# Recommendation network with split fp32r weights: splits, feature order, last layer 3 and weight loads rearranged

### Which function is being tuned?

```python
fm = emb_table[jnp.arange(N_CAT)[None, :], cat_idx]
h = relu(dense_x @ Wd1 + bd1)
h = relu(h @ Wd2 + bd2)
dense = relu(h @ Wdf + bdf)
Z = jnp.concatenate([fm, dense[:, None, :]], axis=1)      # 27 vectors of 128
S = jnp.einsum('bie,bje->bij', Z, Z)
x = jnp.concatenate([S[:, iu, ju], dense], axis=-1)       # 351 + 128
x = relu(x @ Wt1 + bt1)                                   # 1024
x = relu(x @ Wt2 + bt2)                                   # 1024
x = relu(x @ Wt3 + bt3)                                   # 512
x = relu(x @ Wt4 + bt4)                                   # 256
return sigmoid(x @ Wo + bo)
```

### What was edited?

- Weights: the splits 0 to 6 still make their second rounded copy in PSUM (`MID_SPLITS` is 7); the splits 7 to 10 are now made as those of layer 3 were, by one rounding into SBUF and one subtraction from it. Some splits stand later in the orders of ScalarE and VectorE, and layer 2 of tile 0 waits for each chunk of w2 when it comes to it, where layer 1 waited for all of them before its first turn.
- Loads: from the fifth split on, the load of a chunk of w1 or w2 is issued when the one before it has landed, not the one before that.
- Features: the tables are made the same for the first three tiles, so that VectorE's copies for the groups 1 and 3 stand elsewhere among the low parts of the activations; `dense_products(6)` of the start goes behind the last grams; at the end of each tile `transpose_features(t + 1, 7)` goes ahead of `turn(t, 4)`.
- Last tile: layer 3 is done in column halves of 256 (48 products in place of 24), the first half's turn goes among the products of the second, and the second half's turn goes into the middle of layer 4.

```diff
--- before.py
+++ after.py
@@ -47,11 +47,11 @@
 
 
 PRODUCTS_1, PRODUCTS_2, PRODUCTS_3 = 6 * PAIR_CHUNKS, 6 * M1, 3 * M2
-FEATURES_1 = [{8: [0]}, {2: [0], 17: [1]}, {2: [0], 17: [1]}, {}]
-FEATURES_2 = [{2: [1], 20: [2], 32: [3]}, {16: [2], 26: [3], 46: [4]}, {16: [2], 26: [3], 46: [4]}, {}]
-FEATURES_3 = [{2: [4], 16: [5]}, {10: [5]}, {10: [5]}, {}]
-GRAMS_2 = [{8: 0, 38: 1}, {4: 0, 32: 1}, {4: 0, 32: 1}, {}]
-GRAMS_3 = [{22: 2}, {16: 2}, {16: 2}, {}]
+FEATURES_1 = [{6: [0]}] * 3 + [{}]
+FEATURES_2 = [{3: [1], 18: [2], 28: [3], 46: [4]}] * 3 + [{}]
+FEATURES_3 = [{10: [5]}] * 3 + [{}]
+GRAMS_2 = [{10: 0, 34: 1}] * 3 + [{}]
+GRAMS_3 = [{16: 2}] * 3 + [{}]
 FIRST_COLUMNS = 2 * SET_BLOCKS
 
 
@@ -59,9 +59,10 @@
 TURN_2 = PRODUCTS_2 // 2 + 6
 TURN_2B = 6
 TURNS = 5
+LAST_TURN = 7
 
 SPLITS = [("w2", 0), ("w2", 1), ("w2", 2), ("w1", 0), ("w1", 1), ("w1", 2)] + [("w2", k) for k in range(3, M1)] + [("w3", k) for k in range(0, M2, 2)]
-MID_SPLITS = PAIR_CHUNKS + M1
+MID_SPLITS, SPLITS_12 = 7, PAIR_CHUNKS + M1
 SPLITS_1 = 1 + SPLITS.index(("w1", 2))
 
 COLS = {}
@@ -274,15 +275,15 @@
             sp.dma_start(w1d[:], wt1[PAIRS:PAIRS + E, :]).then_inc(w1d_in, 16)
             load_to_split(1)
             sp.dma_start(bt1[:], bass.AP(tensor=rows_in.tensor, offset=rows_in.offset + ROW1, ap=[[0, P], [1, TOP[1]]])).then_inc(bt1_in, 16)
-            for n in range(2, MID_SPLITS):
-                sp.wait_ge(w_in[n - 2], 16)
+            for n in range(2, SPLITS_12):
+                sp.wait_ge(w_in[n - (2 if n < 5 else 1)], 16)
                 load_to_split(n)
             sp.wait_ge(gathered[0][NG - 1], 16 * GROUP_BLOCKS[NG - 1])
             sp.dma_start(bc[:], bass.AP(tensor=rows_in.tensor, offset=rows_in.offset, ap=[[0, P], [1, N_ROWS]])).then_inc(rows_sem, 16)
-            for n in range(MID_SPLITS, len(SPLITS)):
-                if n == MID_SPLITS + 1:
+            for n in range(SPLITS_12, len(SPLITS)):
+                if n == SPLITS_12 + 1:
                     sp.wait_ge(rows_sem, 16)
-                elif n > MID_SPLITS + 1:
+                elif n > SPLITS_12 + 1:
                     sp.wait_ge(w_in[n - 2], 16)
                 load_to_split(n)
             sp.wait_ge(w_in[len(SPLITS) - 1], 16)
@@ -432,6 +433,8 @@
                     if n == TURN_2:
                         turn(t, 2)
                     h, k, part = n // (3 * M1), n % (3 * M1) // 3, n % 3
+                    if t == 0 and h == 0 and part == 0:
+                        pe.wait_ge(w_lo, 1 + SPLITS.index(("w2", k)))
                     cols = slice(h * HALF2, (h + 1) * HALF2)
                     if h == 0 and k % 4 == 0 and part == 0:
                         pe.wait_ge(a1_hi, 2 * t + k // 4 + 1)
@@ -462,6 +465,33 @@
                     last = pe.matmul(mp[:, 0, :], a[:, k, :], w[:, k, :], start=(n == 0), stop=(n == PRODUCTS_3 - 1))
                 last.then_inc(l3_ready, 1)
 
+            def last_layer_3(t):
+
+                for half in range(2):
+                    for h in range(2):
+                        for n in range(PRODUCTS_3 // 2):
+                            if half == 0 and h == 1 and n == 0:
+                                turn(t, 3)
+                            if half == 1 and h == 1 and n == LAST_TURN:
+                                last_turn(t, 0)
+                            k, part = 4 * half + n // 3, n % 3
+                            if h == 0 and n == 0:
+                                pe.wait_ge(a2_hi, 2 * t + half + 1)
+                            if h == 0 and n == 2:
+                                pe.wait_ge(a2_lo, 2 * t + half + 1)
+                            a, w = ((a2h, w3h), (a2h, w3l), (a2l, w3h))[part]
+                            last = pe.matmul(gp[:, 2 + h, 0:TOP[3] // 2], a[:, k, :], w[:, k, h * 2 * P:(h + 1) * 2 * P],
+                                             start=(half == 0 and n == 0), stop=(half == 1 and n == PRODUCTS_3 // 2 - 1))
+                        if half == 1:
+                            last.then_inc(l3_ready, 1)
+
+            def last_turn(t, h):
+
+                pe.wait_ge(raw_ready, TURNS * t + 4 + h + 1)
+                for c in range(2):
+                    last = pe.transpose(tp[:, h, c * P:(c + 1) * P], raw[:, 0, (2 * h + c) * P:(2 * h + c + 1) * P], ident[:])
+                last.then_inc(turned, 1)
+
             def layer_4(t):
 
                 if t == 0:
@@ -469,6 +499,8 @@
                 for k in range(M3):
                     if t < TILES - 1 and k == 0:
                         pe.wait_ge(a3_ready, t + 1)
+                    if t == TILES - 1 and k == 2:
+                        last_turn(t, 1)
                     if t == TILES - 1 and k % 2 == 0:
                         pe.wait_ge(a3_ready, t + 1 + k // 2)
                     last = pe.matmul(mp[:, 1, 0:TOP[4]], a3[:, k, :], w4[:, k, :], start=(k == 0), stop=(k == M3 - 1))
@@ -492,10 +524,10 @@
             transpose_features(0, 5)
             dense_products(5)
             grams(0, 2)
-            dense_products(6)
             transpose_features(0, 6)
             transpose_features(0, 7)
             grams(0, 3)
+            dense_products(6)
             dense_products(7)
             transpose_pairs(0)
             for t in range(TILES - 1):
@@ -503,20 +535,15 @@
                 layer_2(t)
                 layer_3(t)
                 transpose_features(t + 1, 6)
+                transpose_features(t + 1, 7)
                 turn(t, 4)
-                transpose_features(t + 1, 7)
                 grams(t + 1, 3)
                 layer_4(t)
                 transpose_pairs(t + 1)
             t = TILES - 1
             layer_1(t)
             layer_2(t)
-            layer_3(t)
-            for h in range(2):
-                pe.wait_ge(raw_ready, TURNS * t + 4 + h + 1)
-                for c in range(2):
-                    last = pe.transpose(tp[:, h, c * P:(c + 1) * P], raw[:, 0, (2 * h + c) * P:(2 * h + c + 1) * P], ident[:])
-                last.then_inc(turned, 1)
+            last_layer_3(t)
             layer_4(t)
             pe.wait_ge(logits_ready, TILES)
             pe.transpose(mp[:, 0, 0:P], logits[:], ident[:]).then_inc(logits_turned, 1)
@@ -586,19 +613,21 @@
             features(0, 2)
             split_hi(4)
             features(0, 4)
-            for n in range(5, 8):
-                split_hi(n)
+            split_hi(5)
+            split_hi(6)
             features(0, 6)
+            split_hi(7)
+            pairs_out(0)
             split_hi(8)
-            pairs_out(0)
             split_hi(9)
-            split_hi(10)
             for t in range(TILES - 1):
                 for n in range(PRODUCTS_1):
                     for g in FEATURES_1[t].get(n, ()):
                         if g % 2 == 0:
                             features(t + 1, g)
                 layer_1_hi(t, 0)
+                if t == 0:
+                    split_hi(10)
                 for n in range(PRODUCTS_2):
                     if n == TURN_1B:
                         layer_1_hi(t, 1)
@@ -742,15 +771,14 @@
             features(0, 5)
             split_lo(5)
             dense_products_out(5)
-            dense_products_out(6)
             split_lo(6)
-            split_lo(7)
             features(0, 7)
             turn_sums(0)
+            dense_products_out(6)
             dense_products_out(7)
+            pairs_lo(0)
+            split_lo(7)
             split_lo(8)
-            pairs_lo(0)
-            split_lo(9)
             for t in range(TILES - 1):
                 for n in range(PRODUCTS_1):
                     for g in FEATURES_1[t].get(n, ()):
@@ -758,12 +786,14 @@
                             features(t + 1, g)
                     if n == PRODUCTS_1 // 2:
                         layer_1_sum(t, 0)
-                        if t == 0:
-                            split_lo(10)
                 layer_1_lo(t, 0)
+                if t == 0:
+                    split_lo(9)
                 layer_1_sum(t, 1)
                 for n in range(PRODUCTS_2):
                     if n == TURN_1B:
+                        if t == 0:
+                            split_lo(10)
                         layer_1_lo(t, 1)
                         if t == 0:
                             for k in range(11, 14):
@@ -798,9 +828,9 @@
             for h in range(2):
                 layer_2_sum(t, h)
                 layer_2_lo(t, h)
-            ve.wait_ge(l3_ready, t + 1)
             for h in range(2):
-                ve.tensor_tensor(raw[:, 0, 2 * h * P:2 * (h + 1) * P], mp[:, 0, 2 * h * P:2 * (h + 1) * P],
+                ve.wait_ge(l3_ready, t + h + 1)
+                ve.tensor_tensor(raw[:, 0, 2 * h * P:2 * (h + 1) * P], gp[:, 2 + h, 0:TOP[3] // 2],
                                  bc[:, ROW3 + 2 * h * P:ROW3 + 2 * (h + 1) * P], ALU.add).then_inc(raw_ready, 1)
             last_layers(t)
```

### Where does the old version spend its time?

The page is one execution under the profiler, slowest core; times in us unless marked ns, Lnnn a source line. Parts: engine busy times, 40 slices in busy tenths (PEclk is TensorE's granted clock), DMA queues, the critical chain, the costliest instruction groups (busy, mean ns, idle before and its releaser), DMA issues.

```text
span 182.5 us, 3791 instructions
## 1 busy us (share of the span) xinstructions
PE 162.7 (89%) x1657; PEld 115.4 (63%) x1657; DVE 71.2 (39%) x131; ACT 58.9 (32%) x97; POOL 101.4 (56%) x111
## 2 busy tenths in 40 slices
PE   2999996668889999889899997898999978999983
PEld 1334463244677878567687875676878766778851
DVE  5014467847559612362313122715121255321311
ACT  3377578576626402222121112221112031201110
POOL 3777777777778777777777777777750000000000
PEclk9999999965699999999999999999999999999998
DMA  2998888568853122122122122222220000000000
GB/s 66 329 381 227 263 274 274 185 219 282 267 173 129 31 61 57 47 58 60 44 61 56 45 61 55 49 58 56 49 60 1 0 4 0 0 0 4 0 0 0
DMA packets 6674, 18.18 MB, mean 100 GB/s; under 512 B 2309, under 2 KB 2441, under 8 KB 6530
## 3 DMA queue, kind: packets, MB, share of 16 engines
q1 hardware_dynamic: 3330, 11.12, 18.7%
q0 software_dynamic: 3328, 6.82, 14.4%
HBM read 17.93 MB, written 0.00 MB: 98 GB/s over the span
## 4 chain that ended last, share of the span: by engine, by line
PE 69%; DVE 10%; POOL 10%; issue 5%; DMA 3%; ACT 2%; DVEq 0%
PE mp L441 25%; PE mp L462 13%; PE mp L412 10%; POOL rows L311 10%; PE gp L376 6%; PE tp L420 5%; PE gp L366 5%; DVE xb L688 3%; PE mp L347 2%; DMA rows<-in_emb,row_of 2%; PE gp L388 1%; DVE w2l L660 1%; DVE raw L721 1%; PE mp L474 1%; DMA idx<-in_cat_idx 1%
## 5 line engine op out<-in xcount | busy, mean ns | idle before, releaser
L311 POOL DMA_INDIRECT rows<-in_emb,row_of x104 | 100.5, 967 | 33.4 <-issue 29.3
L441 PE MATMUL mp<-w2h,a1l 128*128 128x512 f32 x64 | 26.4, 413 | 1.2 <-DVE a1l L704 1.2
L441 PE MATMUL mp<-w2l,a1h 128*128 128x512 f32 x64 | 26.0, 407 | 0.0
L441 PE MATMUL mp<-w2h,a1h 128*128 128x512 f32 x64 | 25.6, 401 | 0.0
L543 ACT COPY zt<-gp 128x512 f32<-128x512 f32 x16 | 9.4, 587 | 41.5 <-PE gp L366 41.4
L366 PE MATMUL gp<-ident,rows 128*128 128x128 f32 x104 | 17.1, 280 | 3.8 <-DMA rows<-in_emb,row_of 3.8
L366 PEld LDWEIGHTS gp<-ident,rows 128*128 128x128 f32 x104 | 13.2, 144 | 10.0 <-DMA rows<-in_emb,row_of 5.8
L376 PEld LDWEIGHTS gp<-zt 128*32 128x32 f32 x1024 | 11.6, 113 | 9.3 <-issue 8.8
L376 PE MATMUL gp<-zt 128*32 128x27 f32 x1024 | 13.8, 198 | 3.0 <-DVE zt L682 3.0
L710 DVE TENSOR_TENSOR raw<-mp,bc 128x512 f32<-128x512 f32 x8 | 5.5, 692 | 27.6 <-PE mp L441 27.6
L660 DVE TENSOR_TENSOR w2l<-w,tp 128x1024 fp32r<-128x1024 f32 x8 | 9.7, 1217 | 13.6 <-ACT tp L532 13.6
(11 more groups left out here) (71 smaller groups left out, 207.0 us busy)
## 6 DMA issues: line engine op xcount, KB each, us to landing
w<-in_wt SPq DMA_DIRECT2D x13, 512.0 KB, 5.2
rows<-in_emb,row_of POOLq DMA_INDIRECT x104, 2.8
w<-in_wt SPq DMA_DIRECT2D x3, 468.0 KB
bc<-in_rows SPq DMA_DIRECT2D x1, 1024.0 KB, 5.4
wd_sb<-in_wd SPq DMA_DIRECT2D x1, 512.0 KB, 3.6
w1d<-in_wt SPq DMA_DIRECT2D x1, 512.0 KB, 6.7
bt<-in_rows SPq DMA_DIRECT2D x1, 512.0 KB, 9.4
wdf_sb<-in_wdf SPq DMA_DIRECT2D x1, 128.0 KB, 3.0
```

The source lines that it names most:

```text
L311: pool.indirect_dma_start(out=rows[:, n % RING, :], out_offset=None, in_=emb.rearrange("c v e -> (c v) e"), in_offset=bass.IndirectOffsetO ...
L441: last = pe.matmul(mp[:, h, :], a[:, k, :], w[:, k, cols], start=(k == 0 and part == 0), stop=(k == M1 - 1 and part == 2))
```

### What were the times without the change?

| what | value |
|---|---|
| time before, median of 3 runs | 184.44 us (183.68 to 184.88) |
| the profiled execution's own time | 184.35 us |
| its span | 182.5 us |
| TensorE matmul busy | 162.7 us (89%) |
| TensorE weight load busy | 115.4 us (63%) |
| VectorE busy | 71.2 us (39%) |
| ScalarE busy | 58.9 us (32%) |
| GpSimd busy | 101.4 us (56%) |
| share of TensorE in the chain that ended last | 69% |
| shares there of VectorE and of GpSimd | 10% and 10% |
| layer 2 products (L441), 192 of 128x512 | 78.0 us busy |

### Faster or slower?

The edit saved 2.8% of the run time.

| | before | after |
|---|---|---|
| time, median of 10 runs each | 184.44 us (182.96 to 186.89) | 179.01 us (178.18 to 180.22) |
| ratio, 95% interval | | 0.9718 (0.9681 to 0.9755) |
| the profiled execution's own time, its span | 184.35, 182.5 us | 178.07, 176.3 us |
| mean granted clock of TensorE in it | 0.969 | 0.979 |
| TensorE matmul busy | 162.7 us | 160.9 us |

The account below looks back on a forecast made before the run. The prediction took TensorE to bound the kernel from about 44 us on. Gains of 2.4 us at tile ends, 1.2 in layer 2, 1.0 at the start and nothing net at the end sum to 4.6: 179.8 us, range 178.0 to 182.4.

Parts of the forecast that it names:

- End of each tile: End of the first three tiles: transposing group 7 ahead of layer 3's turn saves 0.8 us, three times: 2.4 us.
- Copies behind the low part of layer 1's activations (a1l) in layer 2 of the two middle tiles: Layer 2 of tiles 1 and 2: VectorE's group 1 copies move behind a1l, removing TensorE waits in two places: 1.2 us.
- Last layer 3 in halves: Last tile: some 0.5 us less as half of layer 4 overlaps, 0.3 to 0.5 us more for 48 products; net nothing.
- the way to the other side: Weight loads hold halved products at 0.19 us, adding 3.5 us; starved splits add 2 us: 185.3 us. Chance of slower 0.03.
- Start: Start of the kernel, up to layer 1's turns in tile 0: less waiting and earlier copies, counted as 1.0 us.
- The wait for a split at the first turn goes and split 9 takes part of it back: Layer 1, tile 0: the 1.14 us wait before the first turn goes; split 9 ahead of the second sum takes part back.
- Earlier copies and pair sums give some tenths: Start: earlier copies of group 7 and pair sums, with less traffic beside the gathers, give some tenths of a us.
- The clock was expected to stay low up to about 50 us: Start: the clock falls to 0.5 to 0.6 around 37 to 50 us and was expected to stay so.
- Loads one at a time: Start: less traffic beside the gathers, counted with earlier copies and pair sums as some tenths of a us.

### Why was the prediction right, and what in it was not?

Measured 179.0 us, forecast 179.8 in a range of 178.0 to 182.4: 5.2 us gained by the ratio of 0.9718 (0.9681 to 0.9755) against 4.6 forecast. **The main cause is that waits of TensorE for VectorE inside the tiles are filled or gone**: some 3.5 us of the gain, and these two parts alone on the kernel before gave 2.2 and 1.3 us in their traces. The new start gave 1.3 us more by its times and the halved last layer 3 0.24 us in its trace, 5.0 us together. Nor is the gain one of the clock: at a mean granted clock of 0.975 or less the kernel before took 184.71 us in the mean (27 runs) and the kernel after 179.52 (5 runs).

- **End of each tile, forecast 2.4 us: right.** The transposes of the last group of features were put ahead of the turn of layer 3 (the transposes that bring its sum back), so that their copy runs under the turn. That alone shortened the way from the turn to the next layer 1 by 0.69, 0.58 and 0.89 us, 2.16 us together, and the kernel's time by 2.3 us when its runs are held against those of the kernel before at the same mean clock. The wait existed because VectorE and TensorE both had the same order, sum, turn, transposes, copy, although the transposes need nothing of the sum.
- **Copies behind the low part of layer 1's activations (a1l) in layer 2 of the two middle tiles, forecast 1.2 us: right.** The new tables of features and grams alone took the two waits of 0.61 us away and shortened the two middle tiles by 0.65 us each. As a time it is not proven, 0.9962 with an interval that reaches 1.0008; the trace carries it. Together with the change at the tile ends the tiles 1 and 2 became 1.85 and 1.65 us shorter, where the two parts alone, each held against the kernel before over the same stretches, give 1.39 and 1.48. Of that remainder of some 0.6 us most lies in the last grams at the end of tile 1: from their start to VectorE's first work on them passed 1.01 us before, 1.34 with the tile ends changed alone, 1.14 with the new tables alone, and 0.95 after. Why grams of the same size take 0.8 to 1.3 us at the tile ends, no run shows.
- **Last layer 3 in halves, forecast nothing: 0.24 us.** The forecast took 0.5 us from the wait behind the layer and added 0.3 to 0.5 us for 48 products of 256 columns in the place of 24 of 512. (Its own figures, 0.12 to 0.13 us for one against 0.234, would add 0.14 to 0.62.) The products start 0.118 us apart:

```profile
166.06 0.28 PE L483 MATMUL gp<-w3h,a2l 128*128 128x256 f32 x1
166.18 0.28 PE L483 MATMUL gp<-w3h,a2h 128*128 128x256 f32 x1
```

  against 0.234 us for 512 columns, so the halving adds under 0.1 us by the products. Layer 3 did become 0.41 us longer from its first product to its last (5.83 to 6.24), but most of that is the turn of the first half of its sum, which now stands among them. From the last product of layer 3 to VectorE's sum behind layer 4 the time fell from 3.85 to 3.15 us (169.84 to 172.99), 0.70 us in the place of the forecast 0.5. The weight loads, on which the way to the other side was built, take 0.19 us each and start 0.12 us apart in the same stretch, so they overlap one another and don't set the pace. The Trainium skill, page "TensorE: Matmul & The Clock Gate", section "Back-to-back issue gap", gives N/2.4 + 2.5 ns for an isolated product, by which I estimate 0.109 us for 256 columns and 0.216 for 512; this trace measures 8% more in both. For a stream of weight loads and products of 512 columns the same section gives some 131 ns, and this trace, at 0.234 us, doesn't agree.
- **Start, forecast 1.0 us: this is the step that was mis-sized, and its size came near in part by luck.** Up to the second turn of tile 0 the trace gained 1.39 us; the new start alone (new order of the splits, four of them without their copy in PSUM, one dense product moved) gave a ratio of 0.9928 (0.989 to 0.9967), 1.3 us. Three things were in the forecast.
  - The wait for a split at the first turn goes and split 9 takes part of it back: it does, the second turn waits 0.67 us for its sum in the place of 0.98 us at the first. With the upper clock in all of them, the stretch from the first product of layer 1 to the second turn fell from 8.2 us with the old start to 7.4 to 7.7, 0.5 to 0.8 us.
  - Earlier copies and pair sums give some tenths: they don't. Layer 1 started at 44.48 us instead of 43.94. Two dense products now stand ahead of the transposes of the pairs, 2.88 us at 40.62, where before there was one, and these transposes start at 43.34 instead of 42.12, although VectorE and ScalarE had made the first pairs ready for them by 42.4.
  - The clock was expected to stay low up to about 50 us: it did not. In the trace of before the lower level lasts through the first eight products of layer 1, 0.42 us apart; after, it is over at 43 us and they are 0.235 us apart. Between two traces of the old start, one at each level, that makes 1.4 us (9.6 against 8.2 us), and it is the larger part of this term in the traces.

  In the two traces of before and after the sum closes: 0.5 us from the splits and 1.4 from the clock, less the 0.54 by which layer 1 starts later, is 1.4 us, and 1.39 were measured. The gain by the clock, which the forecast left out, and the loss at the start of layer 1, which it had as a gain, cancel in part.

  It isn't proven that the clock is the change's doing: five traces of five with the new start have the upper level in layer 1, but so has one of five with the old start, that with only the tile ends changed. At like mean clock the new start alone still gained, 182.14 us (2 runs at 0.99) against 183.39 of the kernel before (14 runs at 0.985 or more), and 183.54 (7 runs) against 184.31 (3 runs) at 0.975 to 0.985. That is 0.8 to 1.3 us on few runs; what share the clock has in the 1.3 us stays open. What the new start surely does is to take away the chain of splits, which held the old first turn at 49.8 us even at the upper clock.
- **Loads one at a time, forecast in "some tenths" as less traffic beside the gathers: nothing to be seen.** With loads two at a time and all else as after, on the same chip, 178.57 us against 178.85, intervals 0.964 to 0.975 and 0.966 to 0.9791. TensorE waited 3.6 to 4.5 us for gathers with either.
- **The way to the other side (185.3 us) didn't happen**: the weight loads didn't hold the halved products (0.118 us apart), and no split was starved: layer 1's second turn came earlier, not later.

### What carries over to other kernels?

Where an engine waits for a sum, look for work in its own order that needs nothing of that sum, and put it ahead of the wait, with the copy that follows it under the next step: here that moved the grams forward by 0.90 us and brought the next layer 1 forward by 0.58 to 0.89 us, three times. Order an engine's copies by when the bound engine needs them, not by when their input is ready. A start that holds loads, gathers and a clock that falls and returns scatters by more than small changes are worth: read those from distances inside one trace, and compare times only between runs of like clock.

### What did the runs show of the hardware?

**A subtraction with both operands in SBUF lengthens gathers.** VectorE takes the same 1.22 us for 128x1024 with the second operand in PSUM or in SBUF, and GpSimd takes 0.94 us in the median to issue a gather. Beside the latter some gathers, not all, take up to 1.96 us. In the timeline of after (VectorE, then GpSimd):

```profile
44.85 2.40 DVE L692 TENSOR_TENSOR w2l<-w,w2h 128x1024 fp32r<-128x1024 f32 x2
44.86 0.94 POOL L312 DMA_INDIRECT rows<-in_emb,row_of  x1 [0.30 <-issue]
46.11 1.96 POOL L312 DMA_INDIRECT rows<-in_emb,row_of  x1 [0.30 <-issue]
```

Before, 3 of the 104 gathers were longer than 1.2 us (1.54 to 1.96), all beside the four such subtractions of w3; after, 5 were (1.49 to 1.96), beside the eight of w2 and w3. In the trace of before with four more splits of this form, and nothing else changed, there were 4. The last gather starts at 136.50 us instead of 134.68, although the first started 0.16 us earlier. The page "SBUF — State Buffer" of the Trainium skill, section "Who interferes with whom", has the pair of ports that the two engines share and says that such a VectorE instruction contends with what GpSimd reads, but infers that the issue of a DMA is not held by it; here it is, by up to 1.0 us. It costs little yet. But the slack is used up, as the chain of after at the end of tile 0 shows, where the last gather of tile 1 lands as TensorE comes to it:

```profile
71.54 2.63 DMA rows<-in_emb,row_of
...
74.22 0.44 PE gp L367 x2
```

Here the grams start 0.78 us after the turn, in the place of the 0.58 us of the other tile ends, so some 0.2 us are lost already. I expect that a tile order that is still faster will wait for the gathers at this place; no run shows it.

**The slow stretch has no fixed place.** With the same order of work up to there, it began between 38 and 40 us, behind times in which TensorE had waited for gathers, and ended at 43 us in one trace (only the transposes of group 7 put first) and between 48 and 49 in three (the kernel before, that with the new tables alone and that with the halved last layer 3 alone). The runs of the kernel before with a high and with a low mean clock are 1.3 us apart (183.39 and 184.71).
